# Later and earlier places for small matmuls in TensorE's order, wider share matmuls, and transposes moved behind the scores, in a four-layer graph kernel on eight cores

### What does this kernel compute?

```
# layer 2
L_norm = d_inv_sqrt[:, None] * (diag(deg) - A) * d_inv_sqrt[None, :]
_, U = jnp.linalg.eigh(L_norm)
h = relu(einsum('mn,bnd->bmd', U.T, x) @ W1 + b1)
x = layernorm(x + einsum('nm,bmd->bnd', U, h @ W2 + b2))
# layer 3
Xq = (x @ W_lin.T).reshape(bt, n, heads, dh);  Xv = (x @ W_val.T).reshape(...)
e = einsum('behd,hd->beh', leaky_relu(Xq[:, src] + Xq[:, dst], 0.2), a) + log(A[src, dst] + 1e-8)
attn = segment_softmax(e, src)
x = layernorm(x + segment_sum(attn * Xv[:, dst], src) @ W_out.T)
```

### What was edited?

Six things are changed: the column counts ahead of the first section count (14600 to 13800), of the points matmul (1800 to 3450) and of the second section count (13300 to 12700); the eight share matmuls of block two take 132 columns in place of 4 (only the first 4 of each are read later, the rest is overwritten by the next or left unread); the transposes of x for tiles 0 to 3 and 4 to 7, which stood behind the scores of graphs 13 and 14, stand behind those of the last graph, in the same banks; ScalarE's copy of the low scores comes ahead of its two copies of the transposes; the scaling of `APAD` by 0.8 moves from block two to block one on GpSimd, and the semaphore counts follow.

```diff
@@ -43,9 +43,9 @@
 REFLECT_COLS = 1650
 
 REFLECT_AT = 2 * T
-SETUP_COLS = 14600
-POINT_COLS = 1800
-PASS_COLS = (13300, 13300, 13300)
+SETUP_COLS = 13800
+POINT_COLS = 3450
+PASS_COLS = (12700, 13300, 13300)
 LAST_COLS = 1000
 FACTOR_COLS = 17000
 SWAP_COLS = 1400
@@ -483,6 +483,7 @@
             g.tensor_tensor(PARTS[:, :, :], E.W[:, :, Q_AT:V_AT],
                             E.a_row[:, :].rearrange("p (o d) -> p o d", o=1).to_broadcast([P, 2, D]), ALU.mult)\
                 .then_inc(S.parts_sb, 1)
+            chain(g.tensor_scalar(E.APAD[:, :, :], E.APAD[:, :, :], 0.8, None, ALU.mult))
             for c in range(CH):
                 chain(g.tensor_scalar(E.SRCT[:, c, :], E.colm[:, 0:N], ecol[:, 0, c:c + 1], None, ALU.is_equal))
                 chain(g.tensor_scalar(E.DSTT[:, c, :], E.colm[:, :], ecol[:, 1, c:c + 1], None, ALU.is_equal))
@@ -1663,11 +1664,9 @@
                 pool.wait_ge(pool_s, k + 1)
                 g.tensor_tensor(x[:, HALF:TILES, :], x[:, HALF:TILES, :],
                                 b2s[:, k:k + 1, :].to_broadcast([P, HALF, D]), ALU.add).then_inc(biased_sb, 1)
-            g.tensor_scalar(APAD[:, :, :], APAD[:, :, :], 0.8, None, ALU.mult).then_inc(heads_sb, 1)
             g.memset(AQ[:, :, :, :], 0.0).then_inc(heads_sb, 1)
+            g.tensor_copy(AHL[:, :, :], APAD[:, :, :]).then_inc(heads_sb, 1)
             pool.wait_ge(heads_sb, 2)
-            g.tensor_copy(AHL[:, :, :], APAD[:, :, :]).then_inc(heads_sb, 1)
-            pool.wait_ge(heads_sb, 3)
             high, low = slice(ROWS - HEADS, ROWS), slice(2 * ROWS - HEADS, 2 * ROWS)
             g.tensor_tensor(AHL[:, :, low], APAD[:, :, high], AHL[:, :, high].bitcast(F32), ALU.subtract)\
                 .then_inc(heads_sb, 1)
@@ -1769,7 +1768,7 @@
 
                 pe.wait_ge(ql_sb, 4)
                 for t in range(TILES):
-                    last = mm(ps[:, 5, t * HEADS:(t + 1) * HEADS], UHT[:, t * P:(t + 1) * P], W2c[:, 0:HEADS],
+                    last = mm(ps[:, 5, t * HEADS:(t + 1) * HEADS + P], UHT[:, t * P:(t + 1) * P], W2c[:, 0:HEADS + P],
                               start=True, stop=True)
                 last.then_inc(aq_ps, 1)
 
@@ -1800,7 +1799,7 @@
 
 
                 if b == 0:
-                    pe.wait_ge(heads_sb, 4)
+                    pe.wait_ge(heads_sb, 3)
                 col0 = ROWS - HEADS - HEADS * b
                 for part, R in enumerate((RH, RL)):
 
@@ -1823,10 +1822,8 @@
                     mm(ps[0:ROWS, 4, :], AQ[:, :, :, :].rearrange("p t s h -> p (t s h)"), GS[:, :].bitcast(F32),
                        start=False, stop=False)
                 scores(b)
-                if b == GB - 3:
-                    transposed(0, SLOTS[b % len(SLOTS)])
-                if b == GB - 2:
-                    transposed(1, SLOTS[b % len(SLOTS)])
+            for h in range(2):
+                transposed(h, SLOTS[(GB - 3 + h) % len(SLOTS)])
 
             pe.wait_ge(xv_sb, 1)
             for t in range(HALF):
@@ -1946,12 +1943,12 @@
                 slot = SLOTS[b % len(SLOTS)]
                 a(RH[:, b % BUFFERS, :, :], ps[:, slot:slot + 2, :], ACT.Relu).then_inc(relu_high_sb, 1)
 
+            act.wait_ge(score_ps, GB)
+            a(ESL[:, :], ps[ROWS:2 * ROWS, 4, :], ACT.Copy).then_inc(low_score_sb, 1)
             for h in range(2):
                 act.wait_ge(xv_ps, h + 1)
                 bank = SLOTS[(GB - 3 + h) % len(SLOTS)]
                 a(XRT[:, :, h * HN:(h + 1) * HN], ps[:, bank:bank + 2, :], ACT.Copy).then_inc(xv_sb, 1)
-            act.wait_ge(score_ps, GB)
-            a(ESL[:, :], ps[ROWS:2 * ROWS, 4, :], ACT.Copy).then_inc(low_score_sb, 1)
 
             a(warm[:, :], ident[0:1, 0:1], ACT.Exp)
             def values(h):
```

### What does the profiler show before the change?

The page is one execution under the profiler, slowest core; times in us unless marked ns, Lnnn a source line. Parts: engine busy times, 40 slices in busy tenths (PEclk is TensorE's granted clock), DMA queues, the critical chain, the costliest instruction groups (busy, mean ns, idle before and its releaser), DMA issues. The chain is left out here.

```text
span 522.6 us, 8561 instructions; the slowest of 8 cores (514.2 to 522.6 us)
## 1 busy us (share of the span) xinstructions
PE 484.2 (93%) x2231; PEld 357.0 (68%) x2233; DVE 416.2 (80%) x2951; ACT 183.2 (35%) x403; POOL 178.0 (34%) x257
## 2 busy tenths in 40 slices
PE   4598999999999979999989989999999969998995
PEld 3357878888899868788666564444887748776573
DVE  3576898889788766787789899799999847674995
ACT  1325444132422222321364331121114727563345
POOL 2406634142433332323443160000000547800994
PEclk9799999999999989999989989999999979798998
DMA  7997200000000000000000000000000002500002
GB/s 165 308 330 238 82 1 2 1 2 1 2 1 1 2 1 1 1 2 1 1 2 0 3 0 1 1 1 1 1 1 2 0 1 39 83 1 0 1 2 80
DMA packets 12528, 17.75 MB, mean 34 GB/s; under 512 B 3008, under 2 KB 9664, under 8 KB 12480
## 3 DMA queue, kind: packets, MB, share of 16 engines
q1 hardware_dynamic: 9072, 14.58, 9.1%
q0 software_dynamic: 1664, 1.57, 1.9%
q10 hardware_dynamic: 1744, 1.07, 0.9%
HBM read 14.59 MB, written 1.05 MB: 30 GB/s over the span
## 5 line engine op out<-in xcount | busy, mean ns | idle before, releaser
L560 PE MATMUL ps<-arena,lstm_weights 128*128 128x256 f32 (+2 forms) x768 | 160.9, 362 | 3.6 <-POOL arena L435 3.5
L560 PEld LDWEIGHTS ps<-arena,lstm_weights 128*128 128x128 f32 x768 | 131.4, 194 | 17.9 <-POOL arena L435 4.0
L918 ACT ACTIVATE arena<-ps,w_bias 128x256 f32<-128x256 f32 (+2 forms) x126 | 46.5, 446 | 104.3 <-PE ps L560 103.0
L560 PE MATMUL ps<-arena,w 128*128 128x512 f32 x128 | 55.6, 594 | 0.0
L1152 DVE TENSOR_SCALAR ps<-ps 128x1 int32<-128x1 int32 x62 | 10.3, 166 | 49.1 <-PE ps L508 48.8
L560 PEld LDWEIGHTS ps<-arena,w 128*128 128x128 f32 x128 | 24.1, 190 | 29.9 <-issue 29.9
L843 ACT ACTIVATE arena<-ps 128x1024 f32<-128x1024 f32 x18 | 18.4, 1020 | 65.6 <-PE ps L560 65.6
L424 POOL TENSOR_TENSOR arena<-arena 128x256 f32<-128x256 f32 (+2 forms) x18 | 11.6, 643 | 86.2 <-ACT arena L918 86.0
L1315 DVE RECIPROCAL rc<-pivot 128x24 f32<-128x24 f32 x124 | 37.6, 303 | 0.0
L1642 POOL TENSOR_TENSOR b_pro_low<-b_srcT,b_at_low 128x512 fp32r<-128x512 f32 x24 | 24.2, 1042 | 30.3 <-DVE b_at_low L2097 29.3
L446 POOL TENSOR_SCALAR neg_mean<-row_sums 128x4 f32<-128x4 f32 x4 | 0.9, 234 | 97.0 <-ACT x L853 97.0
(11 more groups left out here) (462 smaller groups left out, 1091.7 us busy)
## 6 DMA issues: line engine op xcount, KB each, us to landing
lstm_weights<-in_WihT SPq DMA_DIRECT2D x4, 1024.0 KB, 14.0
lstm_weights<-in_WhhT SPq DMA_DIRECT2D x3, 1024.0 KB, 19.4
w<-in_L_W SPq DMA_DIRECT2D x1, 2048.0 KB, 19.4
w<-in_L_W SPq DMA_DIRECT2D x1, 1024.0 KB, 23.1
out<-lstm_weights SPq DMA_DIRECT2D x4, 256.0 KB, 2.2
x<-in_x ACTq DMA_DIRECT2D x2, 256.0 KB, 5.3
x<-in_x SPq DMA_DIRECT2D x2, 256.0 KB, 7.1
w_g<-in_Wg ACTq DMA_DIRECT2D x2, 256.0 KB, 9.0
```

What stands on the lines that cost most here:

```text
L560: ins = nc.tensor.matmul(out, lhsT, rhs, **flags)
L918: return a(GATE[:, (LSTM + u) % SLOTS, q, 0:n], gate_ps(LSTM + u, q, n), func, bias=bias[:, b:b + 1])
```

### How long did it take before?

| what | us |
|---|---|
| time, median of 3 | 526.17 (523.97 to 526.23) |
| the profiled execution's own time; span of its slowest core (core 0) | 524.35; 522.6 |
| spans of the eight cores | 514.2 to 522.6 |
| busy in the span: PE, DVE, ACT, POOL | 484.2, 416.2, 183.2, 178.0 |
| granted TensorE clock, core 0, 438 to 442 us of the span | 1.00 |
| the same, 444 to 450 us | 0.50 |
| the same, 452 to 472 us | 1.00 |

### Did it help?

Run time went down by 2.5%.

The changed kernel took 511.95 us (511.44 to 514.22, four runs) against 525.62 us of the kernel before, a ratio of 0.9753 with a 95% interval of 0.9715 to 0.9792.

What follows compares the result with a forecast made beforehand. TensorE was taken to bound the kernel nearly everywhere, busy 484.2 of 522.6 us. Section counts 2.6, transposes 1.5 and shares 1.3 summed to 5.4 us, taken as 5.0, giving 521.2 us, range 517.5 to 524.6.

Steps and rivals of the forecast that it cites:

- Section counts: Block one: earlier counts and more columns at the points remove TensorE's whole 2.6 us wait there.
- Transposes: Ahead of the softmax: two sets, 1.7 us, move into TensorE's 2.0 us wait for the exponentials; gain about 1.5 us.
- Shares: Block two's share matmuls: at 132 columns the half-clock dip may go, about 3 us at even odds, entered as 1.3 us.
- VectorE's relu pace: Shares: about 3 us are won before this pace takes over.
- Scaling of the attention vectors: GpSimd: moving the scaling gives nothing, as GpSimd has slack there.
- The way to the other side: Half-clock stretches stay, two more at about 3 us each eat the gain: 528 us; slower by over 0.5% given 0.06.

### Why was the prediction wrong?

The direction and the three places were right; the size was not. It forecast 5.0 us and a range down to 517.5 us, and 13.7 us were measured. The step that failed is the pricing of TensorE's clock: a stretch at half clock was counted once, behind the narrow share matmuls, as 3 us at even odds, and the waits at the points and for the exponentials were priced at their own length, with nothing for the clock behind them. The runs showed stretches at half clock behind all three places, worth some 8 us on cores 4 to 7.

**The main cause of the gain** is that TensorE's granted clock no longer falls from 1.00 (2.4 GHz) to 0.50 (1.2 GHz) at three places. With useless matmuls alone added to the kernel before, so that TensorE neither idled at the points and the exponentials nor ran its shares 4 columns wide, the time fell from about 527 us to 517.3 to 519.6 us, and on cores 4 to 7 the three stages concerned lost 7.9 us. The whole change is worth 12.1 us on these four cores. The other 4 us or so are waits and work taken from the chain. On cores 0 to 3 the whole change is worth 9.5 us from the hand-over of the tridiagonal matrix on, as three of them had shorter stretches at half clock before.

**Section counts.** The forecast was that TensorE's wait of 2.6 us at the points goes and nothing else. From the hand-over of the tridiagonal matrix to the second section count the median core won 5.1 us (61.7 to 56.6). The wait gave about 2 (2.6 less 0.4 for 250 columns more ahead of the second count, and a new wait of 0.3 us stands there), and the half clock behind it, 3.4 us on four cores and 6.8 on the other four, the rest: 1.7 or 3.4. With the wait put back alone, 1.89 us of waiting cost 3.7 us; with that wait filled by useless matmuls the clock stayed full on all eight cores.

**Transposes.** The forecast was 1.5 us by moving 1.7 us of work into TensorE's 2.0 us wait for the exponentials. With the transposes put back, 1.8 us came back ahead of the last scores, and the part from there to the transposes of the exponentials was 0.2 us shorter, 1.6 us together, so this term was right. It left out the stretch of 3.4 us at half clock behind that wait, which shows as the 1.5 us by which the part from the transposes of the exponentials to the end became shorter (45.5 to 43.9), though nothing in it was changed.

**Shares.** The forecast was about 3 us at even odds, entered as 1.3 where half is 1.5. The stretch at half clock behind the shares went on all cores. From the first share matmul to the matmul that adds the shares the kernel before takes 28.8 us on the three cores where the stretch was 6.8 us and 30.3 us on the five where it was 10.2; with only useless work added it takes 25.9 us on the four cores whose clock was full throughout. So the clock's part is 2.9 or 4.4 us: the 3 us were about right for three cores, too little for five, and the odds halved them. With the shares at 4 columns alone the stretch came back on all eight cores and the kernel took 517.0 us. I had VectorE's relu pace limit this gain; TensorE shows no idle time between the first score and the added shares in either trace, so no such limit shows.

**Scaling of the attention vectors.** Forecast as nothing. It was not undone alone; it ran as 1.14 us on GpSimd in block one, and no wait on it shows in either trace. In the kernel before, the last GpSimd step that depends on it ended 8.5 us ahead of the first score.

**The way to the other side**, two more stretches at half clock, did not happen: no core has one at a place where none had it before. It named the right mechanism with the wrong sign. The mechanism stood in the profile before: the three places are three of the eight low digits of the granted clock, and windows show 0.50 right behind two that are 38% and 37% busy and one that is full of 4-column matmuls. By the Trainium skill, page "TensorE: Matmul & The Clock Gate", section "HAM oscillation — how this bites in real kernels", a wait of TensorE makes the gate throttle it and the next piece of work starts cold. The trace agrees in kind, with 3.4 to 6.8 us at 0.50 behind the wait at the points; the waits in the page's example are 3 to 5 us long, this one 2.6 us.

### What carries over to other kernels?

Price a wait of a TensorE-bound kernel as its length plus half of the half-clock stretch that the trace shows behind it; here 1.89 us of waiting cost 3.7. Look at the granted clock in windows just behind each wait and each row of very narrow matmuls, on all cores, before summing up a change. If useful work can't be moved into such a gap, useless matmuls into a bank that nobody reads can be worth trying: at three places together they alone won 7 us or more. At the points alone they won 1.2 us in their stage, and on cores 4 to 7 nothing over the rest of the program (248.4 us against 248.3 with the idle wait).

### What did the runs show of the hardware?

- Narrow matmuls let the clock fall though TensorE shows as busy. Sixteen records of the shares took 1.88 us in the chain at 4 columns and 2.00 us at 132; at 4 columns 6.8 us or more at 0.50 followed on every core of both kernels that had them so, and at 132 columns none did. Widening all eight cost 0.12 us.
- The same wait does not always cost the clock: with the transposes back, 2.01 us of waiting made it fall on 2 of 8 cores, and in the kernel before on all 8; with the column counts back, 2.75 us of waiting did not on four cores while 2.0 us did on the other four. In both of these experiments the cores on which it fell had stood at 0.81 for 15 us within 25 us ahead of the wait, and the others for 6 us or not at all; but in the kernel before it fell on all cores without any 0.81. What decides it was not found.
- The eight cores run the same program without waiting for each other, and still handed over the tridiagonal matrix between 258.0 and 268.5 us of their spans; of the 12.8 us between the slowest cores' spans in the two traces 3.6 are such a difference and not the change, and 9.1 were won behind that point.
- In the later profiles, and in neither of the first two, the clock stood at 0.81 for 11 to 15 us on cores 0 to 3 (in all but one of them) and 5 or 6 us on cores 4 to 7, at the same place of the program. Where TensorE bounds the work this loses at most 0.19 of the stretch, 1 to 3 us, an estimate, which is why times of the later sets are not subtracted from the 511.95 us of the first.
